# Cross-attention front part: wk and wq loaded once, row maxima in three rounds, weighing to counting in four groups of heads

**Profiler page.** The page is one execution under the profiler, slowest core; times in us unless marked ns, Lnnn a source line. Parts: engine busy times, 40 slices in busy tenths (PEclk is TensorE's granted clock), DMA queues, the critical chain, the costliest instruction groups (busy, mean ns, idle before and its releaser), DMA issues. The chain is left out here.

```text
span 150.8 us, 2800 instructions; the slowest of 8 cores (147.0 to 150.8 us)
## 1 busy us (share of the span) xinstructions
PE 131.7 (87%) x938; PEld 96.0 (64%) x938; DVE 81.2 (54%) x250; ACT 84.7 (56%) x299; POOL 65.0 (43%) x68
## 2 busy tenths in 40 slices
PE   6599788977999999679988999999968898989992
PEld 2178554524543897456775899679845586769970
DVE  0613797871236189889507424226987961642502
ACT  3016447634721499589861767629958985243510
POOL 3311067999802089900002499955992000200600
PEclk9959999776899999999999999999999999999999
DMA  5989999910029518400000000020000000000002
GB/s 167 230 236 379 275 302 349 322 47 4 2 33 281 145 41 231 145 0 4 0 0 0 0 7 2 0 69 0 2 4 0 2 0 4 0 0 0 4 0 70
DMA packets 5992, 12.66 MB, mean 84 GB/s; under 512 B 606, under 2 KB 2138, under 8 KB 5978
## 3 DMA queue, kind: packets, MB, share of 16 engines
q1 hardware_dynamic: 5690, 12.14, 27.2%
q10 hardware_dynamic: 288, 0.34, 0.8%
HBM read 11.69 MB, written 0.26 MB: 79 GB/s over the span
## 5 line engine op out<-in xcount | busy, mean ns | idle before, releaser
L902 POOL TENSOR_TENSOR rstd<-veps,mhalf 128x1 f32<-128x1 f32 x8 | 4.5, 571 | 41.1 <-DVE veps L982 35.3
L926 POOL TENSOR_TENSOR wqkv_lo<-wqkv_landed,wqkv_hi 128x1024 fp32r<-128x1024 f32 x6 | 14.2, 2377 | 13.3 <-ACT wqkv_hi L800 13.3
L526 PE MATMUL ps<-warmer 128*128 128x512 bf16 x62 | 18.3, 422 | 1.2 <-DVE warmer L971 1.2
L846 ACT ACTIVATE xprobs<-xprobs,nm 128x128 f32<-128x128 f32 (+1 forms) x32 | 14.3, 451 | 3.9 <-DVE nm L1089 3.6
L947 POOL TENSOR_TENSOR rnorm<-ssq,mhalf 128x8 f32<-128x8 f32 x8 | 14.1, 1763 | 0.7
L929 POOL TENSOR_TENSOR w_lo<-w_landed,w_hi 128x768 fp32r<-128x768 f32 (+1 forms) x8 | 13.2, 1674 | 0.2
L1089 DVE CUSTOM_DVE_ANT_0 xprobs<-ps,late,rnorm 128x128 f32<-128x128 f32 (+1 forms) x32 | 11.9, 412 | 0.9 <-PE ps L679 0.5
L1133 DVE SCALAR_TENSOR_TENSOR wkq<-ps,late,gates 128x256 f32<-128x256 f32 (+1 forms) x12 | 5.6, 481 | 12.3 <-ACT gates L883 12.1
L762 PE MATMUL ps<-w,wkq 128*128 128x256 f32 (+1 forms) x48 | 11.1, 383 | 0.0
L526 PEld LDWEIGHTS ps<-warmer 128*128 128x128 bf16 x62 | 5.9, 105 | 8.1 <-issue 4.2
L810 ACT ACTIVATE xprobs<-ps 128x512 f32<-128x512 f32 x16 | 8.4, 602 | 4.7 <-PE ps L602 4.7
(11 more groups left out here) (126 smaller groups left out, 320.9 us busy)
## 6 DMA issues: line engine op xcount, KB each, us to landing
wqkv_landed<-in_wqkv SPq DMA_DIRECT2D x6, 512.0 KB, 5.5
w_landed<-in_w SPq DMA_DIRECT2D x2, 768.0 KB, 9.1
w<-in_w SPq DMA_DIRECT2D x2, 768.0 KB, 16.9
w_landed<-in_w SPq DMA_DIRECT2D x2, 640.0 KB, 10.6
wo<-in_wo SPq DMA_DIRECT2D x2, 512.0 KB, 15.6
late<-in_late SPq DMA_DIRECT2D x1, 976.0 KB, 9.9
wkq<-in_wk SPq DMA_DIRECT2D x1, 512.0 KB, 6.5
wkq<-in_wq SPq DMA_DIRECT2D x1, 512.0 KB, 7.8
```

The source lines that it names most:

```text
L526: pe.matmul(bank.psum[at][:, :], warmer[:, 0:P], warmer[:, :], start=True, stop=True)
L846: last = act.activation(probs[:, i, at], probs[:, i, at], ACT.Exp, scale=-1.0, bias=nm[:, i, t:t + 1], accum_out=total[:, i, t:t + 1])
L926: pool.tensor_tensor(lo, raw, hi.bitcast(F32), ALU.subtract).then_inc(done["low_w"].sem, 1)
```

**Old kernel.**

- time, median of 2 runs: 159.36 us (156.84 to 161.87)
- the profiled execution: its own time, its span: 152.7 us, 150.8 us (8 cores: 147.0 to 150.8)
- end of the cross-attention and the second norm (last norm_y): 48.1 us of the span
- TensorE 0 to 7.7 us, 7.7 to 15.7 us: busy 4.57 us and 7.54 us, granted clock 1.00 and 0.79
- TensorE 24.8 to 34.7 us, 34.7 to 44.0 us: busy 7.76 us and 8.99 us, granted clock 0.83 and 0.82
- VectorE 15.7 to 24.8 us, ScalarE 24.8 to 34.7 us: busy 8.25 us, busy 4.91 us
- DMA engines 0 to 7.7 us, 7.7 to 24.8 us: 0.76 busy; 0.99 then 0.97 busy
- transfers from issue to landing: wk 512 KB 6.5 us, wq 512 KB 7.8 us, early 76.5 KB 6.7 us
- one ScalarE copy or activation by free size: 16: 205 ns, 64: 226 ns, 256: 476 ns, 512: 600 ns

**Reference program.**

```python
x = x + xattn(layernorm(x), ctx, ctx)        # 16 heads of 16, biased q, k, v, no output projection
x = x + ffn(layernorm(x))                    # two layers of the block below

def xattn(q, k, v):
    qh, kh, vh = heads(q @ wq + bq), heads(k @ wk + bk), heads(v @ wv + bv)
    return merge(softmax(qh @ kh.T / sqrt(16)) @ vh)

def layer(x):                                # twice, 8 heads of 64, window 128
    q, k, v = split(shift_token(x) @ wqkv)
    q, k = rotary_xpos(l2norm(q) * qs, l2norm(k) * ks)
    x = x + local_attention(q, k, v) @ wo
    a, g = split((layernorm(shift_token(x)) * lg + lb) @ w1 + b1)
    return x + (a * gelu(g)) @ w2 + b2
```

**Patch.**

- wk and wq are loaded with each column once (256 KB each) into the space of the probabilities, and copied twice into wkq: wk by ScalarE in 4 steps of two copies (double_k), wq by VectorE in 2 steps of two copies (double_q). `keys` and `queries` wait for their step.
- The row maxima go to `scores` in three rounds: groups 0 and 1, group 2, group 3 (ROUND). `spread` is done by ScalarE, one copy for each half of the tokens, into one tile that is filled further in each round.
- `weigh_values`, `copy_out`, `turn_out`, `attend` and `part_y` work on one group of four heads each; `stats_y` joins four partial counts.
- The lists of all engines are reordered: `queries` and `max_scores` of group 0 come before `keys` of group 3, the first run of warm matmuls is 17 instead of 13, the last 12 instead of 14.
- The rotary tables are made by one GpSimd instruction for each layer, that of layer 1 at the end of layer 0; the split of w1b comes after root_y, and waits for norm_y.

```diff
+ROUND = (0, 0, 1, 2)
     for name in ("wk", "wq"):
-        w = given["L0_xattn_" + name].reshape(D, XH, 1, XD)
-        arrays[name] = by_partition(np.broadcast_to(w, (D, XH, SLOT // XD, XD)).reshape(D, XH * SLOT))
+        arrays[name] = by_partition(given["L0_xattn_" + name])
 CROSS = {
     "PE": [
-        ("warm", 0, 13), ("keys", 0), ("keys", 1), ("turn_x",), ("keys", 2), ("keys", 3), ("queries", 0), ("queries", 1), ("max_scores", 0),
-        ("queries", 2), ("queries", 3), ("max_scores", 1), ("xvalues",), ("max_scores", 2), ("warm", 3, 5), ("turn_max", 0), ("warm", 5, 3),
-        ("scores", 0, 0), ("scores", 0, 1), ("max_scores", 3), ("scores", 1, 0), ("scores", 1, 1), ("warm", 6, 3), ("weigh_values", 0),
-        ("turn_max", 1), ("warm", 8, 2), ("scores", 2, 0), ("scores", 2, 1), ("weigh_values", 1), ("scores", 3, 0), ("scores", 3, 1), ("turn_out", 0),
-        ("weigh_values", 2), ("warm", 10, 2), ("weigh_values", 3), ("warm", 11, 4), ("turn_out", 1), ("warm", 12, 14)],
+        ("warm", 0, 17), ("keys", 0), ("keys", 1), ("turn_x",), ("keys", 2), ("queries", 0), ("queries", 1), ("max_scores", 0), ("keys", 3),
+        ("queries", 2), ("max_scores", 1), ("queries", 3), ("xvalues",), ("max_scores", 2), ("warm", 3, 3), ("turn_max", 0), ("warm", 5, 2),
+        ("scores", 0, 0), ("scores", 0, 1), ("max_scores", 3), ("turn_max", 1), ("scores", 1, 0), ("scores", 1, 1), ("weigh_values", 0),
+        ("turn_max", 2), ("scores", 2, 0), ("scores", 2, 1), ("weigh_values", 1), ("turn_out", 0), ("scores", 3, 0), ("scores", 3, 1),
+        ("turn_out", 1), ("weigh_values", 2), ("warm", 10, 2), ("turn_out", 2), ("weigh_values", 3), ("warm", 11, 2), ("turn_out", 3), ("warm", 12, 12)],
     "ACT": [
-        ("high_k", 0), ("high_k", 1), ("copy_x",), ("high_k", 2), ("high_k", 3), ("high_q", 0), ("high_q", 1), ("sel",), ("high_q", 2), ("high_q", 3),
-        ("high_w", 0, "k"), ("copy_va",), ("high_w", 0, "q"), ("low_max", 0), ("high_w", 0, "v"), ("cross_exp", 0), ("cross_exp", 1),
-        ("cross_exp", 2), ... ("cross_exp", 7), ("low_max", 1), ("cross_exp", 8),
-        ("cross_exp", 9), ("cross_exp", 10), ("copy_out", 0), ("cross_exp", 11), ... ("cross_exp", 15), ("copy_out", 1)],
+        ("double_k", 0), ("double_k", 1), ("high_k", 0), ("double_k", 2), ("double_k", 3), ("high_k", 1), ("copy_x",), ("high_k", 2), ("high_q", 0),
+        ("high_q", 1), ("high_k", 3), ("high_q", 2), ("sel",), ("high_q", 3), ("high_w", 0, "k"), ("high_w", 0, "q"), ("copy_va",), ("spread", 0),
+        ("low_max", 0), ("high_w", 0, "v"), ("cross_exp", 0), ("cross_exp", 1), ("spread", 1), ("cross_exp", 2), ("low_max", 1), ("cross_exp", 3),
+        ("cross_exp", 4), ("cross_exp", 5), ("spread", 2), ("cross_exp", 6), ("low_max", 2), ("cross_exp", 7), ("cross_exp", 8), ("copy_out", 0),
+        ("cross_exp", 9), ("cross_exp", 10), ("cross_exp", 11), ("copy_out", 1), ("cross_exp", 12), ("cross_exp", 13), ("cross_exp", 14),
+        ("cross_exp", 15), ("copy_out", 2), ("copy_out", 3)],
     "DVE": [
-        ("stats_x", 0), ("stats_x", 1), ("norm_x", 0), ("norm_x", 1), ("low_k", 0), ("low_k", 1), ("low_k", 2), ("low_k", 3), ("low_q", 0),
-        ("low_q", 1), ("take", 0), ("take", 1), ("low_q", 2), ("take", 2), ("take", 3), ("low_q", 3), ("take", 4), ("take", 5), ("take", 6),
-        ("take", 7), ("spread", 0), ("take", 8), ("take", 9), ("row_max", 0), ("take", 10), ("take", 11), ("take", 12), ("take", 13), ("take", 14),
-        ("take", 15), ("spread", 1), ("row_max", 1), ("attend", 0), ("part_y", 0),
-        ("attend", 1), ("part_y", 1), ("stats_y", 0), ...
+        ("stats_x", 0), ("stats_x", 1), ("norm_x", 0), ("norm_x", 1), ("double_q", 0), ("double_q", 1), ("low_k", 0), ("low_k", 1), ("low_q", 0),
+        ("take", 0), ("low_q", 1), ("take", 1), ("take", 2), ("take", 3), ("low_k", 2), ("low_q", 2), ("take", 4), ("low_q", 3), ("take", 5), ("take", 6),
+        ("take", 7), ("low_k", 3), ("take", 8), ("row_max", 0), ("take", 9), ... ("take", 13), ("row_max", 1), ("take", 14),
+        ("take", 15), ("row_max", 2), ("attend", 0), ("part_y", 0), ("attend", 1), ("part_y", 1), ("attend", 2), ("part_y", 2), ("attend", 3),
+        ("part_y", 3), ("stats_y", 0), ...
     "POOL": [
-        ... ("low_w", 0, "q"), ("tables",), ("low_w", 0, "v"), ("high_w1", 0, "w1a"), ("low_w", 0, "w1a"),
-        ("high_w1", 0, "w1b"), ("low_w", 0, "w1b"), ("root_y", 0), ("root_y", 1)],
+        ... ("low_w", 0, "q"), ("tables", 0), ("low_w", 0, "v"), ("high_w1", 0, "w1a"),
+        ("low_w", 0, "w1a"), ("root_y", 0), ("root_y", 1), ("high_w1", 0, "w1b"), ("low_w", 0, "w1b")],
 LAYER: "POOL"
-        ("NEXT", "low_w", "w1a"), ("add_bias",), ("NEXT", "low_w", "w1b")],
+        ("NEXT", "low_w", "w1a"), ("add_bias",), ("NEXT", "low_w", "w1b"), ("NEXT", "tables")],
+        def double_k(g):                        # ScalarE
+            if g == 0:
+                act.wait_ge(wx_in[0], 16)
+            each = wkq_once[:, 0, :, g * IN_GROUP * XD:(g + 1) * IN_GROUP * XD].rearrange("p k (h r) -> p k h r", r=XD)
+            for copy in range(2):
+                to = wkq[:, 0, :, P * g:P * (g + 1)].rearrange("p k (h s r) -> p k h s r", s=2, r=XD)[:, :, :, copy]
+                last = act.activation(to, each, ACT.Copy)
+            last.then_inc(done["double_k"].sem, 1)
+        def double_q(u):                        # VectorE
+            if u == 0:
+                dve.wait_ge(wx_in[1], 16)
+            each = wkq_once[:, 1, :, u * P:(u + 1) * P].rearrange("p k (h r) -> p k h r", r=XD)
+            for copy in range(2):
+                to = wkq[:, 1, :, 2 * P * u:2 * P * (u + 1)].rearrange("p k (h s r) -> p k h s r", s=2, r=XD)[:, :, :, copy]
+                last = dve.tensor_copy(to, each)
+            last.then_inc(done["double_q"].sem, 1)
+        def spread_(i):                         # ScalarE
+            of = slice(IN_GROUP * ROUND.index(i), IN_GROUP * (GROUPS - ROUND[::-1].index(i)))
+            act.wait_ge(*done["take"].of(of.stop - 1))
+            if i > 0:
+                act.wait_ge(*done["turn_max"].of(i - 1))
+            for t in range(T):
+                last = act.activation(spread[:, t, :, of], nmax[:, t, of].unsqueeze(1).to_broadcast([P, P // XH, of.stop - of.start]), ACT.Copy)
+            last.then_inc(done["spread"].sem, 1)
-        def spread_(half):                      # VectorE
-            of = slice(half * XH // 2, (half + 1) * XH // 2)
-            dve.wait_ge(*done["take"].of(of.stop - 1))
-            each = nmax[:, :, of].unsqueeze(2).to_broadcast([P, T, P // XH, XH // 2])
-            dve.tensor_tensor(spread[:, half, :, :, of], each, each, ALU.max).then_inc(done["spread"].sem, 1)
-        def copy_out(half):
-            act.wait_ge(*done["weigh_values"].of(2 * half + 1))
-            act.activation(xoT[:, 2 * half:2 * half + 2], bank("weigh_values", half)[:, :].rearrange("p (g t) -> p g t", g=2), ACT.Copy)...
+        def copy_out(g):
+            act.wait_ge(*done["weigh_values"].of(g))
+            act.activation(xoT[:, g], bank("weigh_values", g)[:, 0:N], ACT.Copy)...
+        # turn_out, attend and part_y: the same with g for half, 4 heads and 64 features each
-        def tables():
+        def tables(l):
             pool.wait_ge(late_in, 16)
-            for l in range(LAYERS):
-                for c in range(2):
-                    for s in range(2):
-                        last = pool.tensor_tensor(table[:, l, c, s], rot[:, c, s], scale[:, l, c, s].unsqueeze(1)..., ALU.mult)
+            pool.tensor_tensor(table[:, l] as (c s) t d, rot as (c s) t d, scale[:, l] broadcast over t, ALU.mult)
         def high_w1(l, name):
-            freed(pool, l, name)
+            if name == "w1b":
+                pool.wait_ge(*done["norm_y"].of(T - 1))
```

More of the change, by code:

```diff
@@ L164 @@
-        ("weigh_values", 2), ("warm", 10, 2), ("weigh_values", 3), ("warm", 11, 4), ("turn_out", 1), ("warm", 12, 14)],
-    "ACT": [
-        ("high_k", 0), ("high_k", 1), ("copy_x",), ("high_k", 2), ("high_k", 3), ("high_q", 0), ("high_q", 1), ("sel",), ("high_q", 2), ("high_q", 3),
-        ("high_w", 0, "k"), ("copy_va",), ("high_w", 0, "q"), ("low_max", 0), ("high_w", 0, "v"), ("cross_exp", 0), ("cross_exp", 1),
-        ("cross_exp", 2), ("cross_exp", 3), ("cross_exp", 4), ("cross_exp", 5), ("cross_exp", 6), ("cross_exp", 7), ("low_max", 1), ("cross_exp", 8),
-        ("cross_exp", 9), ("cross_exp", 10), ("copy_out", 0), ("cross_exp", 11), ("cross_exp", 12), ("cross_exp", 13), ("cross_exp", 14),
-        ("cross_exp", 15), ("copy_out", 1)],
@@ L171 @@
-    "DVE": [
-        ("stats_x", 0), ("stats_x", 1), ("norm_x", 0), ("norm_x", 1), ("low_k", 0), ("low_k", 1), ("low_k", 2), ("low_k", 3), ("low_q", 0),
-        ("low_q", 1), ("take", 0), ("take", 1), ("low_q", 2), ("take", 2), ("take", 3), ("low_q", 3), ("take", 4), ("take", 5), ("take", 6),
```

(100 more changed lines are left out.)

2 lines of the change are left out of this document (removed).

**Forecast.** One chain to the second norm sets the pace: wk's landing, projections, row maxima on VectorE, exponentials on ScalarE, short tail. 2.3 + 3 + 0.5 = 5.8 us off 159.36 gives 153.5 us, range 149.5 to 158.

**Outcome.** New time over old: 1.045, so slower.

The changed kernel is slower. Its time is 160.27 us (median of 11 runs, 158.91 to 170.05), the kernel before took 153.49 us in the same session (median of 10, 152.28 to 164.1), and the ratio is 1.045, with a 95% interval of 1.0407 to 1.0494. In some runs of either kernel the cores of one die show a lower granted clock and the time is some per cent longer, which makes the upper ends of the two ranges; all ratios here are taken without those runs. That is about 7 us lost where 5.8 were to be gained. The profiled execution has a span of 157.4 us on its slowest core (8 cores: 155.0 to 157.4), where it was 150.8.

What follows compares the result with a forecast made beforehand.

Steps and rivals of the forecast that it cites:

- Start: From wk's landing to the first scores: wk lands sooner, first row maximum about 2 to 3 us earlier; 2.3 us gained.
- from there VectorE is nearly full: From VectorE's first row maximum: 10.1 us of maxima plus low parts, so 2.3 us carried to the first scores.
- Middle, the stretch of the exponentials: ScalarE's exponentials, 15.9 us for 8.4 of work, would take 12 without waits; 3 of 3.9 us gained.
- tail: Before the second norm, the last attend and part_y handle 64 features instead of 128: 0.5 us gained.
- The strongest way to be slower: TensorE's shorter waits keep its clock near half, 24 to 47 us; exponentials wait for scores; near 163 us; slower: 0.05.
- The layers kept their length: The two layers behind the second norm should keep their length, so the span loses what the chain loses.

**Why the prediction was wrong.**

The prediction said 153.5 us from 159.36, 3.7% faster; measured was a ratio of 1.045 (1.0407 to 1.0494), about 7 us slower. The 159.36 us were the median of two runs and high: ten runs of the same kernel gave 153.49 us, so the forecast is to be read as a ratio of 0.963, and not as the time of 153.5 us.

**The main cause.** TensorE writes its results into seven PSUM banks, handed out in turn. In the new order of its work the projection of keys for the fourth group of heads (keys 3) gets the bank of that for the third (keys 2), and the projection of the values (xvalues) gets the bank of keys 3. These banks are freed when VectorE has computed the low parts of keys from them, and the change had put these low parts behind the fourth and the eighth row maximum. TensorE stood still 3.4 and 3.5 us on every core, and on the slowest core ran at a granted clock of 0.53 behind the first wait. With the two low parts moved forward in VectorE's list, and nothing else, the same kernel took 150.81 us, 0.983 of the kernel before (0.9754 to 0.9913). With all lists left alone and only two banks of the ring skipped it took 151.02 us, 0.992 (0.9886 to 0.9951), and the low parts still came late. So the loss is the reuse of the banks, by both tests.

**Start, said to give 2.3 us to the first scores: this step failed.** Its first half held. Keys began 0.8 us earlier in the mean of the cores, the first eight matmuls took 1.97 instead of 3.65 us on the slowest core (1.96 instead of 3.05 in the mean, as two cores had 1.97 before), and the first row maximum came 1.9 us earlier there (16.42 to 14.49 us) and 2.8 in the mean (16.79 to 14.00). The failing sentence was that from there VectorE is nearly full. It worked 1.14 us of the 6.3 from 17.7 to 24 us, since it waited for matmuls of TensorE that had stood 3.42 us waiting for a bank that VectorE itself held, and now ran at the lower clock. First scores came 7.7 us later in the mean (25.23 to 32.92). The kernel and the diff had what was needed: the results in TensorE's list counted modulo seven, and for the one seven places earlier the place of its last reader in the other engine's list. I counted busy time on VectorE, and did not follow the banks. Even with the two low parts moved forward the first scores came 1.7 us earlier than before (25.23 to 23.55), not 2.3.

**How the loss divides.** Against the changed kernel, moving forward only the low part of keys 2 brought the first scores 4.3 us forward, moving that of keys 3 too another 5.0 us. With warm matmuls filling the two waits, so that the granted clock stayed at 1.00, they came 3.8 us forward while keys 3 still began at 17.96 us. So of 9.4 us about 3.8 are the lower clock behind the waits and 5.5 the standing still.

**Middle, the stretch of the exponentials, said to give 3 us, and tail, said to give 0.5: right in direction, mis-sized.** With the loads and the order of work up to the first scores as before, and the rest of the change, the kernel took 151.63 us, 0.988 of before (0.9778 to 0.9988), and from first scores to the second norm's first transpose it took 19.92 us where before took 21.12: 1.2 us, tail included, where 3 and 0.5 were forecast. The tail from the last exponential to that transpose went from 5.85 to 5.55 us, 0.3 us. The middle was read from the slowest core alone, and that core was not typical. Its second spread on VectorE took 3.61 us, and its exponentials 15.9 us from first to last. On the seven other cores the same spread took 2.19 to 2.20 us, and the mean of all eight from first exponential to last was 14.3 us. After the change it was 13.2; the forecast amounted to 12.9 (3 us off 15.9), so it was the starting value that was off, more than the end. One core of before, on VectorE and on GpSimd:

```profile
23.45 0.29 DVE L1020 TENSOR_TENSOR spread_max<-nmax 128x128 f32<-128x128 f32 x1
...
30.41 2.19 DVE L1020 TENSOR_TENSOR spread_max<-nmax 128x128 f32<-128x128 f32 x1
```

```profile
30.09 2.36 POOL L926 TENSOR_TENSOR wqkv_lo<-wqkv_landed,wqkv_hi 128x1024 fp32r<-128x1024 f32 x1
32.38 1.53 POOL L936 CAST w_hi<-w_landed 128x1536 fp32r<-128x1536 f32 x1
```

The spread ends at 32.60 us, just behind GpSimd's subtraction at 32.45. On the slowest core it went past that boundary, at 31.5 us, and ended at 33.06, just behind the cast (32.92).

**The strongest way to be slower.** The prediction named a clock near half from 24 to 47 us because TensorE's waits were cut shorter, with 163 us. The loss came otherwise: at a granted clock of 0.53 from 17.7 to 24 us and 0.76 from 24 to 31, behind two long waits ahead of the exponentials, and the 160.27 us being near 163 is chance, since 163 was counted from 159.36 (2.3% slower, where 4.5% was measured). A part of it did show: from 34 to 44 us the slowest core had a clock of 0.66, where before it had 0.82 to 0.83, and the eight cores from first to last exponential 0.79 in the mean, where before they had 0.88. The cores at 0.75 took 1.0 us longer there than those at 0.86. Yet the stretch was shorter than before, and it was much the same in the kernel with the two low parts moved (0.80), which was faster than before, so this is not the cause of the loss. The layers kept their length within 0.4 us (102.95 to 103.36), as forecast.

**What to carry to other kernels.**

Where banks or buffers are handed out in turn, a change of order in one engine's list changes who shares a buffer. For each unit, find the one that had the buffer before it, find its last reader, and see what stands ahead of that reader in its own engine's list; do this before adding up busy times. A short read that frees a buffer belongs ahead of long work that needs nothing from it: here the late place of two reads of 0.48 us cost 9.4 us. And read a duration that carries a sum on all cores, since the slowest core can be the odd one.

**What the runs showed of the hardware.**

- The two waits of TensorE cost more than themselves: 3.42 and 3.51 us long, they put the first scores back by 4.3 and 5.0 us. On the slowest core four matmuls of keys took 2.04 us behind the first, at a granted clock of 0.53 (nearly all at the 1.2 GHz level), and 1.10 us where matmuls on zeros filled the same wait, at 1.00 (2.4 GHz). On two of the eight cores these four took 1.10 us behind the wait too, and xvalues later were slow.
- From the first exponential to the last the changed kernel took 12.6 us on three cores, with a granted clock of 0.86, and 13.6 us on five, with 0.75, at the same list of work. Nothing was changed to set the clock of this stretch alone, so that the clock makes the whole 1.0 us is not shown.
- A VectorE instruction that reads its two inputs from SBUF took 0.29 us with GpSimd between instructions, and, on the same shape, 2.19 to 2.20 us on seven cores, where GpSimd did a subtraction of 2.36 us meanwhile, and 3.61 us on the slowest, where it outlasted the subtraction and the cast behind it. The Trainium skill, page "GPSIMD Engine Reference", section "Key points", says that GpSimd shares its SBUF interfaces with VectorE, with contention for VectorE instructions with two SBUF inputs; the end of the spread 0.15 us behind the end of GpSimd's instruction agrees. On ScalarE a spread of eight heads, as two copies, took 0.39 us, and one of four heads 0.35 us, the latter while GpSimd was busy. No run here kept the spread on VectorE with GpSimd idle, so this is read from the traces alone.
- The copies that double the columns were cheap: four of 128x128 on ScalarE took 0.91 us from the first start to the last end, four of 128x256 on VectorE 0.90 us.
